# Layer 1's keys, values and node sums computed inside the second edge stage

### What is the reference?

```python
xn = layernorm(x)
# edge part: messages of 106,250 edges, summed at their destination
h    = linear(xn, lin1_w0, lin1_w1) * node_attr          # the table rows, 6250 x 256
w    = silu(edge_scalars @ fc_w1 / 8**.5) @ fc_w2        # 4 x 64 weights of each edge
z    = segment_sum(edge_attr * w * h[src], dst)
# node part: linear attention, 8 heads of 64
q, k, v = split(xn @ Wqkv.T, 3)
k, v = instnorm(k), instnorm(v)                          # (t - mean) / sqrt(var + 1e-5), by head
kv   = einsum('hnd,hne->hde', k, v) / N                  # the node sums (the gram)
mix  = (q @ kv) @ Wout.T + bout
x    = x + linear2(z) + skip(xn) + mix
x    = x + ffn1(layernorm(x))
```

### What does the change do?

`front1` is removed. The table rows (`rows`) are computed in `ffn0` from the transposed nodes that it has on the chip anyway, and stored from there; the weights that `front1` loaded and prepared are loaded and prepared in `ffn0`, and the sums `z` are zeroed there by GpSimd, a sixth of a plane with each chunk. Keys, values, norms and gram of one chunk of nodes are spread over five groups of `edges1`: in each of the first four, TensorE computes one product (125 x 512) into the one bank `pKV`, ScalarE copies it and squares it head by head with a running sum, and each tile's scaled values and the gram follow. Only the values are scaled, by one factor for both norms. The fold stands in the groups behind the last chunk. To make room in PSUM, `pU` has one bank in place of two, the one-hot weights two slots in place of three, and the sums of a group are transposed and added to `z` in the step that computes them. The loop body has ten groups in place of six; the gathered rows have five slots in place of three. The diff, cut:

```diff
+PER = 5
+LAST = PER * CHUNKS
...
 ffn0, SyncE
+                def later_weights():
+                    sp.dma_start(ew1[:, :, :], env["ew1_d"]).then_inc(s_wt, 16)
...
+                    if lo >= 4:
+                        store_rows(u - 4, s % 2)
 ffn0, ScalarE
+                def rows(u, s, lo):
+                    if lo >= 2:
+                        hold(act, s_sr[s], (u // 2) * 32)
+                    hold(act, s_Y, u + 1)
+                    for t in range(2):
+                        last = nc.scalar.activation(trow[:, s, t, :], pY[:, t * C:t * C + C], ACT.Copy,
+                                                    scale=attr[:, bass.ds(u * 2 + t, 1)])
+                    last.then_inc(s_row2, 1)
 ffn0, GpSimd
+                    if u >= 1:
+                        k, i = (u - 1) // 6, (u - 1) % 6
+                        nc.gpsimd.memset(z[:, k, ZC * i:min(NPAD, ZC * i + ZC)], 0.0)
 ffn0, TensorE
+                def rows(u, s, lo):
+                    pe.wait_ge(s_xT, u + 1)
...
+                            last = nc.tensor.matmul(pY[:, t * C:t * C + C], xT[:, s, k, t * R:t * R + R], lin[:, k, :],
+                                                    start=k == 0, stop=k == 1)
...
+                    if lo >= 2:
+                        rows(u - 2, s % 2, lo - 2)
...
-def front1(env, z):
...
 edges1
-        rows = sb("rows", [P, 3, T1, C])
+        rows = sb("rows", [P, PER, T1, C])
-        pW, pL, pU = pb("pW", [P, 4, 512]), pb("pL", [P, 512]), pb("pU", [128, 2, 512])
+        pW, pU, pKV, pS = pb("pW", [P, 4, 512]), pb("pU", [128, 512]), pb("pKV", [128, 512]), pb("pS", [128, 512])
...
 edges1, ScalarE
+                    def squares(c, n, lo):
+                        t, b = n // 2, n % 2
...
+                        hold(act, s_kv, 4 * c + n + 1)
+                        nc.scalar.copy((kc, vc)[b][0:R, t, :], pKV[0:R, :]).then_inc(s_cp, 1)
+                        act.wait_ge(s_cp, 4 * c + n + 1)
+                        for h in range(8):
+                            head = pKV[0:R, 64 * h:64 * h + 64]
+                            last = nc.scalar.activation(head, head, ACT.Square, accum_out=(ssk, ssv)[b][:, t, h:h + 1])
+                        last.then_inc(s_read, 1)
+
+                    def root(c, t):
+                        hold(act, s_ab, 2 * c + t + 1)
+                        nc.scalar.activation(sd[:, t, :], ab[:, t, :], ACT.Sqrt).then_inc(s_sd, 1)
+
+                    def scaled(c, t):
+                        hold(act, s_ri, 2 * c + t + 1)
+                        hold(act, s_read, 4 * c + 2 * t + 2)
+                        for h in range(8):
+                            last = nc.scalar.activation(vc[0:R, t, 64 * h:64 * h + 64], vc[0:R, t, 64 * h:64 * h + 64],
+                                                        ACT.Copy, scale=ri[:, t, h:h + 1])
+                        last.then_inc(s_vs, 1)
...
                         if hi <= GROUPS1 - 2:
-                            front(g + 1, (s + 1) % SLOTS, lo + 1)
+                            attributes(g + 1, r + 1, lo + 1)
+                        if in_chunks(hi) and q >= 1:
+                            squares(c, q - 1, lo)
                         if lo >= 1:
-                            copied(g - 1, s + 1, lo - 1)
+                            copied(g - 1, lo - 1)
+                        if hi <= GROUPS1 - 2:
+                            silu(g + 1, r + 1, lo + 1)
+                        if behind_chunk(lo) and q == 0:
+                            root(c - 1, 1)
+                        if behind_chunk(lo) and q == 1:
+                            scaled(c - 1, 1)
+                        if in_chunks(hi) and q == 3:
+                            root(c, 0)
+                        if in_chunks(hi) and q == 4:
+                            scaled(c, 0)
...
 edges1, VectorE (in step, behind the messages of group g)
+                        if lo >= 1:
+                            for i in range(SUB):
+                                add(g - 1, lo - 1, i, bases[i])
+                        if in_chunks(hi) and q in (2, 4):
+                            variances(c, q // 2 - 1)
+                        if in_chunks(hi) and q == 3:
+                            inverse(c, 0)
+                        if behind_chunk(lo) and q == 0:
+                            inverse(c - 1, 1)
...
 edges1, TensorE
+                    def sums(g, r, lo):
+                        pe.wait_ge(s_msg, (g + 1) * PAIRS)
+                        pe.wait_ge(s_oh, g + 1)
+                        if lo >= 1:
+                            hold(pe, s_add, SUB * g)
...
+                    def products(c, n, lo):
+                        t, b = n // 2, n % 2
...
+                        if lo >= 1:
+                            pe.wait_ge(s_read, 4 * c + n)
+                        for k in range(2):
+                            last = nc.tensor.matmul(pKV[0:R, :], xk[:, k, t * R:t * R + R], wkv[:, k, HID * b:HID * b + HID],
+                                                    start=k == 0, stop=k == 1)
+                        last.then_inc(s_kv, 1)
...
+                        second(g, r, lo, 0)
                         if hi <= GROUPS1 - 2:
-                            front(g + 1, (s + 1) % SLOTS, lo + 1)
-                        for i in range(2):
-                            second(g, s, lo, i)
+                            front(g + 1, (q + 1) % PER, lo + 1, c + (1 if q == PER - 1 else 0))
+                        if lo >= 1:
+                            sums(g - 1, r + 1, lo - 1)
+                        second(g, r, lo, 1)
                         if hi <= GROUPS1 - 2:
-                            first(g + 1, s + 1)
-                        if lo >= 2:
-                            flip(g - 2, s, lo - 2)
-                        second(g, s, lo, 2)
+                            first(g + 1, r + 1)
+                        second(g, r, lo, 2)
                         if lo >= 1:
-                            for j in range(ST):
-                                sums(g - 1, s + 5, lo - 1, j)
+                            flip(g - 1)
+                        if in_chunks(hi) and q < 4:
+                            products(c, q, lo)
+                        if behind_chunk(lo) and q in (0, 2):
+                            gram(c - 1, q // 2)
+                        for n in range(2):
+                            if lo == LAST + 6 + 2 * n:
+                                fold(n)
...
```

More of the change, by code:

```diff
@@ L105, in blocks, with turns @@
         body(u, u % SLOTS, u, u, None)
+def turns(eng, body):
+    m = 2 * PER
+    for g in range(m):
+        body(g, g, g, g, g // PER)
+    with eng.Fori(1, LAST // m) as k:
+        for r in range(m):
+            body(k * m + r, r, m, LAST // m * m - 1, k * 2 + r // PER)
+    for g in range(LAST // m * m, GROUPS1):
+        body(g, g % m, g, g, g // PER)
 def hold(eng, sem, value):
@@ L1372, in ffn0, with part @@
         pH, pO, pT = pb("pH", [128, NF // 2, 512]), pb("pO", [R, 512]), pb("pT", [128, 512])
[L1373 to L1374 removed]
+        st = z[0:QB1, 2, 0:2 * NB * GE1].bitcast(I32).rearrange("q (i b e) -> q i b e", i=2, b=NB)
         gm = sb("gm", [QB1, 2, NB, SUB])
[L1376 to L1377 removed]
+        at = [0]
+        def part(parts, n):
+            at[0] += n
+            return z[0:parts, 3, at[0] - n:at[0]]
+        stf = part(QB1, 2 * NB * GE1).rearrange("q (i b e) -> q i b e", i=2, b=NB)
+        dstT, gB = part(P, SLOTS1 * T1), part(P, SLOTS1 * SUB)
+        grow, sp_ = part(1, 2 * SLOTS1 * SUB).rearrange("o (i g) -> o i g", i=2), part(1, SLOTS1 * SUB)
+        attr, attr_raw = env["attr"], sb("attr_raw", [TILES, R])
+        w1011 = sb("w1011", [128, 2, 64])
+        lin, trow, scp = env["g0"], sb("trow", [R, 2, 2, C]), sb("scp", [128, 2, C])
+        ew1, ew2 = env["e1_w1"], env["e1_w2"]
+        tab_v = cv(env["tab1"])
+        SILU_NORM = 1.679
+        INV2 = 128.0 ** -0.5
         pX = pb("pX", [P, NB, 512])
+        pY, pAt = pX[0:R, 0, :], pX[0:R, 1, QB1 * T1:QB1 * T1 + TILES]
+        s_lin, s_lins, s_Y, s_row2, s_wt = (
+            sem("m_" + n) for n in ("linear", "linear_scaled", "Y", "rows", "edge_weights"))
+        s_sr = [sem("m_store_rows0"), sem("m_store_rows1")]
         srcI, dstRel, gd = env["srcI"], env["dstRel"], env["gf1_d"]
@@ L1480, in step @@
                         turn(u - 2, s % 2, lo - 2)
+                    if lo >= 3:
+                        rows(u - 3, (s + 1) % 2, lo - 3)
                     if lo == CHUNKS - 1:
                         turn(u - 1, (s + 1) % 2, lo)
+                        rows(u - 2, s % 2, lo)
                         turn(u, s % 2, lo)
+                        rows(u - 1, (s + 1) % 2, lo)
+                        rows(u, s % 2, lo)
                 sweep(act, CHUNKS, step, 4)
@@ L1643, in indices @@
                                                        ident[0:QB1, 0:QB1])
+                    if i == 0:
+                        pe.wait_ge(s_lin, 32)
```

(96 more changed lines are left out.)

534 lines of the change are left out of this document (196 added, 338 removed).

### What did one profiled run look like?

How to read it: one execution, slowest core, us unless ns; L and a number is a source line. 1 busy time by engine, 2 the same in 40 slices (tenths; PEclk the granted TensorE clock), 3 DMA queues, 4 the chain that set the end, 5 groups by cost and what they waited for, 6 DMA issues and landing times. The chain is left out here.

```text
span 4545.0 us, 78123 instructions
## 1 busy us (share of the span) xinstructions
PE 3514.9 (77%) x23051; PEld 2645.6 (58%) x23051; DVE 2359.9 (52%) x6115; ACT 991.0 (22%) x2350; POOL 1798.6 (40%) x1931
## 2 busy tenths in 40 slices
PE   5577777777777669899799777777777878878387
PEld 3465655565556557688656455555555555557376
DVE  3445554545455456565555455555555555557701
ACT  4222222222222125322134211111111111112022
POOL 2555555555555510001110255555555555510043
PEclk8777887888788889899899787777778787789699
DMA  5532332333223336422221233333333333324211
GB/s 142 142 80 78 82 81 78 82 80 81 78 77 82 99 81 166 119 73 74 63 66 50 59 79 80 79 80 80 80 78 80 78 79 79 80 76 126 62 44 41
DMA packets 375146, 376.57 MB, mean 83 GB/s; under 512 B 189043, under 2 KB 315462, under 8 KB 374933
## 3 DMA queue, kind: packets, MB, share of 16 engines
q0 software_dynamic: 89712, 230.26, 18.5%
q1 hardware_dynamic: 283169, 142.58, 12.7%
q10 hardware_dynamic: 2180, 2.71, 0.2%
HBM read 311.38 MB, written 64.28 MB: 83 GB/s over the span
## 5 line engine op out<-in xcount | busy, mean ns | idle before, releaser
L1999 POOL DMA_INDIRECT e_rows<-tab,e_ix x834 | 788.2, 945 | 923.0 <-ACT e_ix L2021 710.4
L520 POOL DMA_INDIRECT e_rows<-tab,e_ix x835 | 789.8, 946 | 703.1 <-ACT e_ix L648 481.4
L2148 PE MATMUL e_pU<-e_msg,e_oh 128*32 128x128 f32 (+1 forms) x6672 | 543.5, 362 | 221.5 <-issue 218.5
L883 PE MATMUL e_pU<-e_ohp,e_rows 128*128 128x128 f32 x3340 | 537.1, 319 | 120.5 <-issue 114.7
L2148 PEld LDWEIGHTS e_pU<-e_msg,e_oh 128*32 128x32 f32 x6672 | 332.0, 132 | 449.5 <-issue 405.5
L883 PEld LDWEIGHTS e_pU<-e_ohp,e_rows 128*128 128x128 f32 x3340 | 501.5, 232 | 153.8 <-issue 147.8
L2096 DVE TENSOR_TENSOR e_msg<-e_pW,e_rows 128x256 f32<-128x256 f32 x417 | 175.5, 421 | 639.0 <-PE e_pW L2134 591.3
L2098 DVE TENSOR_TENSOR e_msg<-e_pW,e_rows 128x384 f32<-128x384 f32 x834 | 422.2, 548 | 0.0
L2134 PE MATMUL e_pW<-e_w,e_hT 64*128 64x256 f32 x1668 | 359.4, 529 | 56.1 <-issue 44.9
L654 ACT CAST e_ohT<-e_pT 64x640 bf16<-64x640 f32 x167 | 114.4, 685 | 958.6 <-remote 448.5
L864 PE MATMUL e_pT<-ident,e_oh 128*64 128x128 f32 x835 | 153.1, 311 | 217.4 <-issue 130.3
(11 more groups left out here) (409 smaller groups left out, 5546.2 us busy)
## 6 DMA issues: line engine op xcount, KB each, us to landing
e_rows<-tab,e_ix POOLq DMA_INDIRECT x1669
b_xnT<-xnT SPq DMA_DIRECT2D x50, 250.0 KB
xnT<-f_xnT SPq DMA_DIRECT2D x25, 250.0 KB, 3.9
e_xk<-xnT SPq DMA_DIRECT2D x25, 250.0 KB
xnT<-b_xT SPq DMA_DIRECT2D x25, 250.0 KB, 2.9
m_xnT<-xnT SPq DMA_DIRECT2D x25, 250.0 KB
xnT<-m_xT SPq DMA_DIRECT2D x25, 250.0 KB, 2.8
f_xnT<-xnT SPq DMA_DIRECT2D x25, 250.0 KB, 3.0
```

What stands on the lines that cost most here:

```text
L520: nc.gpsimd.indirect_dma_start(out=rows[:, s, j, :], out_offset=None, in_=env["tab0"], in_offset=bass.IndirectOffsetOnAxis(ap=ix[:, s, j:j ...
L883: nc.tensor.matmul(pU[:, s % 2, 2 * W * k:2 * W * (k + 1)], rows[:, s, j, 128 * k:128 * k + 128], ohp[:, s % 3, j, 2 * k:2 * k + 2, :], st ...
L1999: nc.gpsimd.indirect_dma_start(out=rows[:, s % 3, j, :], out_offset=None, in_=env["tab1"], in_offset=bass.IndirectOffsetOnAxis(ap=ix[:, s, ...
L2148: last = nc.tensor.matmul(u8[:, 0:4, :] if c == 0 else u8[:, 3 + c:8:4 - c, :], oh[:, s % 3, ST * i + j, c, :], m[:, 0:4, :] if c == 0 els ...
```

### How long did it take before?

| what | before |
|---|---|
| time, median of 3 runs | 4553.35 us |
| the profiled execution: its own time, span | 4546.72 us, 4545.0 us |
| TensorE busy (matmul), whole span | 3514.9 us, 77% |
| VectorE, ScalarE, GpSimd busy, whole span | 52%, 22%, 40% |
| TensorE busy and granted clock, 2100 to 2200 us (`ffn0`) | 100.00 of 100 us, 1.00 |
| TensorE busy and granted clock, 2300 to 2400 us (`front1`) | 100.00 of 100 us, 1.00 |
| TensorE busy and granted clock, 3500 to 4000 us (`edges1`) | 398.66 of 500 us, 0.78 |
| VectorE, ScalarE, GpSimd busy, 3500 to 4000 us (`edges1`) | 277.92, 63.83, 273.54 of 500 us |

### What happened to the run time?

| | before | after |
|---|---|---|
| time, median | 4553.57 us (4541.96 to 4561.49) | 4702.93 us (4697.55 to 4718.82) |
| profiled execution, its span | 4546.72 us, 4545.0 us | 4708.34 us, 4706.6 us |
| granted clock of the span | 0.829 | 0.812 |

A forecast was written before the change was run, and what follows sets the result against it. TensorE was taken to set the second edge stage's pace, with idle room. 4553 - 292 + 57 + 85 = 4403 us, put at 4390 for a possible clock gain; 8 times in 10 between 4290 and 4490.

The forecast's parts named there:

- The fifth stage gone, 292 us: Fifth stage, first memset to the second edge stage's first instruction: removing it was to save about 292 us.
- Table rows in the feed-forward stage, +57 us: Feed-forward stage: table rows lie on TensorE's unbroken path, 47.2 us, plus some 10 us for the longer end.
- The second edge stage, +85 us, as TensorE sets the pace and has room: Second edge stage: 234.6 us of added TensorE work, half or less paid, about +0.7 us a group, +85 us.
- The room: Segment sums of the second edge stage: 104.2 us of TensorE idle time, 1.8 us a group, could take new matmuls.
- ScalarE is busy only 1.3 us of a group, so its work fits behind the sums: Second edge stage: ScalarE, busy about 1.3 us of a group, was to fit squares and scaling behind the sums.
- A higher clock from denser work: Second edge stage: denser TensorE work may raise the granted clock from 0.78 towards 1.00; forecast lowered from 4403 to 4390 us.
- The strongest other side, 4636 us: Second edge stage: no gap filled, all 235 us paid, single bank and squares add 83 us; slower, chance 0.09.
- half of TensorE's matmuls: Second edge stage: half or a little less of 234.6 us of new matmuls lengthens the groups, +85 us in all.

### Why was the prediction wrong?

The prediction was 4390 us, faster; 4702.93 us was measured, slower by 3.35% (3.18 to 3.52).

The main cause: the change delayed one small copy. In the second edge stage each group's list of indices is copied by ScalarE, then GpSimd issues six gathers by it, the sums on TensorE end about when the gathers beside them do, ScalarE copies the sums, and only then comes the next index copy. This loop sets the time of a group. Before, the index copy stood 0.48 us behind the copy of the sums; the change put SiLU and, in some groups, table loads, a square root or scalings between the two, and it came on average 3.62 us behind. The remainder of the loop is the same (9.92 and 9.86 us). A group took 10.40 us and takes 13.48: 3.08 us more, by the 125 groups that carry node sums 385 us, of the 397 us by which the stage grew. With the index copy put back behind the copy of the sums, and all of the change's work kept, the stage took 1565 us in place of 1864, 299 of the 397 us, and the kernel 4397.32 us, 0.9646 of the kernel before. With that copy alone moved late in the kernel before, its stage grew from 1467 to 1750 us.

Point by point:

- *The fifth stage gone, 292 us.* Right: 290.4 us.
- *Table rows in the feed-forward stage, +57 us.* Right in kind: +45 us. The matmuls took 48.9 us where 47.2 were read, and the 10 us added for a longer end did not come.
- *The second edge stage, +85 us, as TensorE sets the pace and has room.* This step failed: +397 us. VectorE's long wait named TensorE, and what TensorE's sums ended with was not looked for. They ended with the gathers, and the gathers waited for ScalarE's index copy: in 600 us of the trace before, GpSimd waited 186.4 us for that copy. The room, 104.2 us of idle time inside the sums in these 600 us, was not free either: with one gather of six a group the same row has 2.0 us in 500 us, so this idle time comes with the gathers. With TensorE's products and gram cut to 8 columns and ScalarE's work whole, the stage took 1876 us, about as long as with them (1864). With ScalarE's work cut to copies of the products it took 1694 us, and 1591 without any node sums, so TensorE's matmuls and these copies together cost some 103 us there.
- *ScalarE is busy only 1.3 us of a group, so its work fits behind the sums.* This failed in the same way. It was busy for 226.51 of 600 us after, far from full. But the part of its work that stands between the copy of the sums and the next index copy delays the gathers: a table load of 1.28 us, SiLU of 0.49 us and eight scalings of 2.00 us in one group of the trace after. The squares stand behind the index copy, beside the gathers, and that part of the loop grew no longer with them (9.86 against 9.92 us).
- *A higher clock from denser work.* It did not come: the granted clock was 0.77 from 3200 to 3800 us against 0.79 in the same stretch before, a mix of the two levels, 1.2 and 2.4 GHz. A product's matmul took 905 ns there, and 598 ns in the old stage of its own. With one gather of six, where TensorE waited little (busy for 470 of 500 us), it was 0.97, nearly all at 2.4 GHz. The Trainium skill, TensorE: Matmul & The Clock Gate, section "HAM oscillation — how this bites in real kernels", tells of a kernel whose short bursts of matmuls between DMA waits fall back to the lower level time after time. These two runs agree in kind, 0.77 with six gathers a group against 0.97 with one.
- *The strongest other side, 4636 us.* It had the direction, but by another cause: TensorE's work paid in full and ScalarE's squares ahead of its copy of the sums. The runs bear out neither: the stage hardly shortens without TensorE's work, and the time from the index copy to the copy of the sums, in which the squares stand, didn't grow.

Split by the runs, the 397 us are: 124 us for the new order alone (node sums left out, 1591 us; 83 us when reckoned from the kernels' median times), and the remainder for what ScalarE and TensorE do for the node sums. ScalarE's work alone gives nearly all of that. With the index copy early, 1565 - 1467 = 98 us remain (85 us from the medians): the first part of the loop is then 10.68 us in place of 9.92, and 0.76 us by 125 groups are 95 us. So the +85 us of the prediction, and its 4390 us, come near to the change with this one copy put back, 4397.32 us. That is in part luck: no run shows that the 98 us are half of TensorE's matmuls, as the prediction had it. What was missed is the delay of the copy.

One part stays open: why sums end with the gathers, though they read none of the rows under way. Of a hundred groups in the middle of the stage, the last sum is released within 0.7 us of the last packet of the gather traffic in all before, in 96 after, and in 66 with the index copy put back early. With the index copy moved late in the kernel before it is plainest: the last of the 48 sums starts at most 4.1 us after the first, but the release comes 8.1 us after it or later, within 0.4 us of the last packet. Two groups at the end of the stage, kernel after, timelines of TensorE, GpSimd and ScalarE, the first with gathers beside it, the second with none left:

```profile
4141.13 3.21 PE L2146 MATMUL e_pU<-e_msg,e_oh 128*32 128x256 f32 x48
...
4145.42 0.95 POOL L1902 DMA_INDIRECT e_rows<-tab,e_ix  x1 [0.30 <-issue]
...
4147.88 0.58 ACT L1964 COPY e_us<-e_pU 96x512 f32<-96x512 f32 x1 [6.33 <-remote]
...
4153.33 2.38 PE L2146 MATMUL e_pU<-e_msg,e_oh 128*32 128x256 f32 x48
...
4155.82 0.58 ACT L1964 COPY e_us<-e_pU 96x512 f32<-96x512 f32 x1 [2.07 <-PE e_pU L2146]
```

The copy of the sums starts 6.75 us after the first sum in the first group and 2.49 us after it in the second; the ends of matmuls are modelled, so the copy's start is what counts. By the semaphores, from start to release, the sums of a group took 7.00 us on average in the middle of the stage, and 2.68 us with one gather of six. What in a gather holds them up, and whether it holds the matmuls or the word of their end, no run took apart. The loop over ten groups also fetches more instructions (140 packets against 39 on one queue, 158 against 46 on another); its cost was not tried.

### What carries over to other kernels?

When no engine is full, look for the loop: take one instruction of each group, follow what releases it through the engines until it comes round, and measure each leg in the trace; then ask of every instruction that is moved or put in whether it stands on that loop or delays one that does, however short it is. An engine named by the longest wait may itself be waiting, so follow the chain past it before sharing out its idle time. Where one engine's program both closes a turn of the loop and starts the next transfer, as ScalarE's does here, put the start right behind the close, and the long work behind that.

### What did the runs show of the hardware?

- From the first start to the release, the same 48 sum matmuls took 2.4 to 4.5 us in the last groups of the stage, with no gather under way, and 5.6 to 7.1 us in the six groups ahead of these, with six gathers beside them (kernels before and after).
- In the kernel before with its index copy moved late, the last of the 48 sums started 2.7 to 4.1 us after the first, and the release came after 8.1 to 8.6 us, as the last packets of the gathers landed (a hundred groups).
- A square with its sum read out is two instructions on ScalarE: 237 ns for the activation of 64 columns, and 190 ns for the read of the accumulator.
- Going to the square root and back to SiLU loads a table each time: 18 and 18 loads of 1283 ns in 600 us. The Trainium skill, ScalarE activation tables: per-element evaluation and per-set limits, section "What a function is on this engine", gives 1283 ns between functions of different sets; the trace agrees, 1283 ns.
